# Key attention of a four-layer network: 32-row score tiles, queries spread by ScalarE, value products on 64x32 parts of the array

**Profiler page.** One profiled execution on the slowest core, in us unless ns is written; L12 is line 12 of the kernel. 1 busy time (PEld: TensorE's weight loads), 2 busy tenths in 40 slices (PEclk: granted clock), 3 DMA queues, 4 the chain that ended last, 5 costly groups with the idle time before them and its releaser, 6 DMA issues. The chain is left out here.

```text
span 2047.5 us, 42138 instructions
## 1 busy us (share of the span) xinstructions
PE 1486.3 (73%) x13310; PEld 1208.9 (59%) x13310; DVE 1260.1 (62%) x3518; ACT 697.3 (34%) x1705; POOL 583.2 (28%) x1089
## 2 busy tenths in 40 slices
PE   6999799997699962039994999961069936557564
PEld 3777478886477751039983999941058725445353
DVE  5888499885888865014442766653011149969896
ACT  2666334332566630012221554420023312223232
POOL 4555210011111021720007554023710067311221
PEclk9999899999799975569996999965579967768578
DMA  4112000000000000137761111000157711000001
GB/s 150 49 49 52 18 1 0 0 0 1 19 23 21 20 4 9 51 107 204 204 174 43 41 36 31 18 1 22 51 146 200 192 42 40 7 24 19 1 1 41
DMA packets 109033, 108.09 MB, mean 53 GB/s; under 512 B 12656, under 2 KB 88432, under 8 KB 108784
## 3 DMA queue, kind: packets, MB, share of 16 engines
q1 hardware_dynamic: 100720, 89.74, 16.1%
q0 software_dynamic: 8192, 16.79, 2.9%
HBM read 81.32 MB, written 25.17 MB: 52 GB/s over the span
## 5 line engine op out<-in xcount | busy, mean ns | idle before, releaser
L2249 DVE COPY e_xT<-e_pX 128x256 f32<-128x256 f32 x72 | 30.6, 424 | 316.8 <-PE e_pX L2310 316.8
L2310 PE MATMUL e_pX<-W,e_rows 128*128 128x128 f32 x144 | 28.7, 282 | 213.8 <-DMA e_rows<-slots_in 212.6
L2321 PE MATMUL e_H<-e_xT,e_w_up 128*128 128x256 f32 x736 | 173.9, 384 | 1.0 <-DMA e_w_up<-in_f_dram 1.0
L2321 PEld LDWEIGHTS e_H<-e_xT,e_w_up 128*128 128x128 f32 x736 | 136.4, 193 | 17.7 <-DVE e_xT L2249 1.4
L2310 PEld LDWEIGHTS e_pX<-W,e_rows 128*128 128x128 f32 x144 | 18.4, 145 | 216.2 <-DMA e_rows<-slots_in 216.0
L2331 PEld LDWEIGHTS e_pY<-e_w_down,e_h 128*128 128x128 f32 x992 | 119.5, 192 | 25.3 <-issue 17.2
L2331 PE MATMUL e_pY<-e_w_down,e_h 128*128 128x128 f32 x992 | 124.8, 277 | 12.4 <-ACT e_h L2298 11.3
L765 PEld LDWEIGHTS f_pZ<-f_Pr,f_vsp 128*128 128x128 f32 x1024 | 119.2, 192 | 3.0 <-issue 1.1
L765 PE MATMUL f_pZ<-f_Pr,f_vsp 128*128 128x64 f32 x1024 | 117.9, 273 | 0.0
L2170 POOL DMA_INDIRECT slots_in<-R,r_put x96 | 92.2, 960 | 57.1 <-issue 28.9
L428 DVE TENSOR_REDUCE a_mx<-a_S 128x8 f32<-128x1024 f32 x64 | 78.1, 1220 | 30.7 <-PE a_S L513 30.5
(11 more groups left out here) (418 smaller groups left out, 4332.5 us busy)
## 6 DMA issues: line engine op xcount, KB each, us to landing
e_w_up<-in_f_dram SPq DMA_DIRECT2D x40, 384.0 KB, 3.6
e_w_down<-in_f_dram SPq DMA_DIRECT2D x32, 322.0 KB, 3.0
e_rows<-slots_in SPq DMA_DIRECT2D x72, 128.0 KB, 2.9
slots_out<-e_y SPq DMA_DIRECT2D x72, 128.0 KB, 3.6
e_w_up<-in_f_dram SPq DMA_DIRECT2D x32, 256.0 KB, 3.7
e_w_down<-in_f_dram SPq DMA_DIRECT2D x40, 192.0 KB, 3.2
slots_in<-Y SPq DMA_DIRECT2D x32, 160.0 KB, 2.5
a_cK<-in_ctxT_dram SPq DMA_DIRECT2D x64, 64.0 KB, 1.8
```

The costliest lines, as they stand in the source:

```text
L2321: i = nc.tensor.matmul(H[:, banks * p + b, CHUNK * c:CHUNK * (c + 1)], up[:, p, at:at + P], xT[:, p, :], start=True, stop=True)
```

**Starting point.**

| what | before |
|---|---|
| time, median of 3 runs | 2054.62 us (2052.76 to 2059.99) |
| profiled execution, its own time | 2049.46 us |
| its span | 2047.5 us |
| TensorE busy over the span | 1486.3 us (73%) |
| VectorE busy | 1260.1 us (62%) |
| ScalarE busy | 697.3 us (34%) |
| GpSimd busy | 583.2 us (28%) |

**Reference program.**

```python
def _layernorm(x, axis=-1, eps=1e-05): ...
def _L0_ffn_ref(x, Wq, Wk, Wv, Wo, Wff):
    HEADS = 16
    EPS = 1e-12
    ...
    q = split_heads(x @ Wq)
    k = split_heads(x @ Wk)
    v = split_heads(x @ Wv)
    scores = jnp.einsum('bqd,bkd->bkq', q, k) / jnp.sqrt(jnp.asarray(D, x.dtype))
    attn = jax.nn.softmax(scores, axis=-1)
    out = jnp.einsum('bkq,bkv->bqv', attn, v)
    z = out.reshape(B, H, S, dh).transpose(0, 2, 1, 3).reshape(B, S, L)
    z = z @ Wo
    z = _l2_normalize(z)
    z = z @ Wff
    z = _l2_normalize(z)
    z = jax.nn.gelu(z, approximate=False)
    return z
...
x = x + _L0_xattn_ref(_layernorm(x, axis=-1), ctx_1024, ...)
x = x + _L0_ffn_ref(_layernorm(x, axis=-1), L0_ffn_Wq, L0_ffn_Wk, L0_ffn_Wv, L0_ffn_Wo, L0_ffn_Wff)
x = x + _L1_xattn_ref(ctx_1024, _layernorm(x, axis=-1), ...)
...
```

**Patch.**

- Queries, keys and values are projected by three products of 128x128 instead of one and eight smaller ones; ScalarE copies all three into a ring of 8 tiles (`qkv`).
- ScalarE spreads the queries over 4 heads with a mask as its scale, four instructions a tile; before, VectorE did it over 8 heads. There is no block-diagonal key tile.
- The scores of a tile come from 8 products of 32 rows, 64 keys and 256 columns, in place of 2 of 128 rows and 512 columns; the score tile takes the same four banks, each half full.
- The scaled V goes by one VectorE instruction into a padded tile, and the value products are 32, each of 64 rows and 32 columns of weights, in place of 16 with 128x128 weights.
- The output product is one instead of two; ScalarE, not VectorE, keeps its second half.
- The exponentials have 6 buffers instead of 2, the lags go up to 11 instead of 9, the steps stand in another order, and the stage is written out without a loop.

Lines taken out are those of the functions above, and are left out here.

```diff
@@ -574,39 +574,33 @@
...
 def key_attention0_stage(net):
...
     nc, X, w = net.nc, net.X, net.w
     SCALE = D ** -0.5
...
+    SG, HG, RING, DEPTH = 4, 4, 8, 6
     with ExitStack() as ctx:
         sb, ps, sem = opener(net, ctx, "f0")
         xn = sb("xn", [P, 2, D])
         xT = sb("xT", [P, 2, P])
...
+        qkv = sb("qkv", [P, RING, 3, P])
+        spread = sb("spread", [P, 2, 2, HG, T])
+        Pr = sb("Pr", [P, DEPTH, HEADS, T])
         mx = sb("mx", [P, 2, HEADS])
         sums = sb("sums", [P, 2, HEADS])
...
+        rden = sb("rden", [P, 2, HEADS, 1])
+        V = sb("V", [P, 2, SG, 160])
+        zT = sb("zT", [P, 2, P])
+        wow = sb("wow", [P, 2 * D])
         junk = sb("junk", [P, D])
...
+        S = ps("S", [P, 2, 2, 512])
+        pA = ps("pA", [P, 512])
+        pZ = ps("pZ", [P, 2, 512])
+        pY = ps("pY", [P, 512])
         s_zero = sem("zero")
...
+        s_xt, s_xts, s_proj, s_qkv = sem("xt"), sem("xt_out"), sem("proj"), sem("qkv")
+        s_spread = sem("spread")
         s_S, s_mx, s_sub, s_exp, s_sum = sem("scores"), sem("max"), sem("sub"), sem("exp"), sem("sum")
         s_rd, s_vs, s_z, s_zt, s_y = sem("rden"), sem("v_out"), sem("z"), sem("zt"), sem("y")
...
+        s_sq, s_wz, s_wzs = sem("squares"), sem("wowff"), sem("wowff_out")
         ln = LayerNorm(net, sb, sem, xn, s_xt)
         block = ctx.enter_context(nc.Block())
...
@@ -617,168 +611,145 @@
         @block.gpsimd
         def _(pool):
             ln.setup(pool)
...
+            nc.gpsimd.memset(V[:], 0.0).then_inc(s_zero, 1)
...
+            pipeline(pool, NT, [(1, lambda u, p: ln.pool_rstd(pool, u, p))],
+                     straight=True)
...
         @block.vector
         def _(dve):
...
+            def softmax(half):
                 def fn(u, p):
...
+                    Sg = S[:, half, :, 0:256].rearrange("p r (h k) -> p r h k", k=T)
+                    top = mx[:, p].rearrange("p (r u h) -> p r u h", r=2, u=2)[:, :, half]
+                    out = Pr[:, u % DEPTH].rearrange("p (r u h) k -> p r u h k", r=2, u=2)[:, :, half]
+                    dve.wait_ge(s_S, 2 * u + half + 1)
+                    nc.vector.tensor_reduce(top, Sg, AX, ALU.max).then_inc(s_mx, 1)
+                    dve.wait_ge(s_mx, 2 * u + half + 1)
+                    free(dve, s_z, u, bufs=DEPTH)
+                    free(dve, s_sum, u, bufs=DEPTH)
+                    nc.vector.tensor_tensor(out, Sg, top.unsqueeze(3).broadcast_to([P, 2, HG, T]),
                                             ALU.subtract).then_inc(s_sub, 1)
                 return fn
...
             def divide_v(u, p):
                 done(dve, s_exp, u)
...
+                free(dve, s_rd, u)
+                nc.vector.tensor_reduce(sums[:, p, :], Pr[:, u % DEPTH], AX, ALU.add).then_inc(s_sum, 1)
                 done(dve, s_sum, u)
                 free(dve, s_vs, u)
...
+                nc.vector.reciprocal(rden[:, p, :, 0], sums[:, p, :]).then_inc(s_rd, 1)
                 done(dve, s_rd, u)
                 free(dve, s_z, u)
...
+                dst = V[:, p].rearrange("p g (h c) -> p g h c", c=40)[:, :, :, 0:8]
+                nc.vector.tensor_tensor(dst, qkv[:, u % RING, 2].rearrange("p (g h c) -> p g h c", g=SG, h=HG),
+                                        rden[:, p].rearrange("p (g h) c -> p g h c", g=SG).broadcast_to([P, SG, HG, 8]),
+                                        ALU.mult).then_inc(s_vs, 1)
...
+            dve.wait_ge(s_zero, 1)
             dve.wait_ge(s_wz, 1)
...
+            nc.vector.tensor_copy(wow[:, D:2 * D], pA[:, 0:D]).then_inc(s_wzs, 1)
+            nc.vector.tensor_copy(wow[:, 0:D], w("f0_wo")).then_inc(s_wzs, 1)
+            pipeline(dve, NT, [(2, lambda u, p: ln.vector_apply(dve, u, p)), (5, softmax(0)), (5, softmax(1)),
+                               (1, lambda u, p: ln.vector_moments(dve, u, p)),
+                               (0, lambda u, p: ln.vector_stats(dve, u, p)), (7, divide_v)], straight=True)
...
         @block.scalar
         def _(act):
...
             def take_xt(u, p):
                 done(act, s_xt, u)
                 free(act, s_proj, u)
...
+                nc.scalar.activation(xT[:, p, :], pA[:, 384:512], ACT.Copy).then_inc(s_xts, 1)
...
+            def take_qkv(u, p):
                 done(act, s_proj, u)
+                free(act, s_S, u, bufs=RING, per=2)
+                free(act, s_vs, u, bufs=RING)
+                nc.scalar.activation(qkv[:, u % RING].rearrange("p a t -> p (a t)"), pA[:, 0:384], ACT.Copy
+                                     ).then_inc(s_qkv, 1)
...
+            def spread_q(u, p):
+                done(act, s_qkv, u)
                 free(act, s_S, u, per=2)
...
+                for j in range(HG):
+                    i = nc.scalar.activation(spread[:, p, :, j, :],
+                                             qkv[:, u % RING, 0].rearrange("p (b t) -> p b t", b=2), ACT.Copy,
+                                             scale=w("mask4")[:, j:j + 1])
+                i.then_inc(s_spread, 1)
...
             def exps(u, p):
                 done(act, s_sub, u, per=2)
...
+                nc.scalar.activation(Pr[:, u % DEPTH], Pr[:, u % DEPTH], ACT.Exp, scale=SCALE).then_inc(s_exp, 1)
...
             def take_z(u, p):
                 done(act, s_z, u)
                 free(act, s_y, u)
...
+                nc.scalar.activation(zT[:, p].rearrange("p (b t) -> p b t", b=2), pZ[:, :, 0:T], ACT.Copy
+                                     ).then_inc(s_zt, 1)
...
             def squares(u, p):
...
+                done(act, s_y, u)
+                nc.scalar.activation(junk[:, :], pY[:, 0:D], ACT.Square,
+                                     accum_out=net.norms[:, 0, u:u + 1]).then_inc(s_sq, 1)
+                nc.scalar.activation(net.Y[:, u, :], pY[:, D:2 * D], ACT.Copy).then_inc(s_sq, 1)
...
+            pipeline(act, NT, [(10, take_z), (6, exps), (3, take_qkv), (4, spread_q), (11, squares), (2, take_xt)],
+                     straight=True)
...
         @block.tensor
         def _(pe):
...
+            nc.tensor.matmul(pA[:, 0:D], w("f0_woT"), w("f0_wff"), start=True, stop=True).then_inc(s_wz, 1)
...
             def transpose_x(u, p):
                 done(pe, ln.s_xn, u)
                 free(pe, s_xts, u, bufs=1)
...
+                free(pe, s_qkv, u, bufs=1)
+                nc.tensor.transpose(pA[:, 384:512], xn[:, p, :], w("ident")).then_inc(s_xt, 1)
...
             def project(u, p):
                 done(pe, s_xts, u)
...
+                free(pe, s_qkv, u, bufs=1)
+                nc.tensor.matmul(pA[:, 0:128], w("f0_wq"), xT[:, p, :], start=True, stop=True)
+                nc.tensor.matmul(pA[:, 128:256], w("f0_wk"), xT[:, p, :], start=True, stop=True)
+                nc.tensor.matmul(pA[:, 256:384], xT[:, p, :], w("f0_wv"), start=True, stop=True
+                                 ).then_inc(s_proj, 1)
...
+            def scores(half):
                 def fn(u, p):
...
+                    if half == 0:
+                        done(pe, s_spread, u)
+                    if u > 0:
+                        pe.wait_ge(s_sub, 2 * u + half - 1)
+                    for b in range(2):
+                        for r in range(2):
+                            at = 64 * r + 32 * half
+                            rows = slice(at, at + 32)
+                            i = nc.tensor.matmul(S[64 * b:64 * b + 64, half, r, 0:256],
+                                                 qkv[rows, u % RING, 1, T * b:T * b + T],
+                                                 spread[rows, p, b].rearrange("p h t -> p (h t)"),
+                                                 start=True, stop=True)
+                    i.then_inc(s_S, 1)
                 return fn
...
+            def product_v(u, p):
+                done(pe, s_vs, u)
+                free(pe, s_zt, u, bufs=1)
+                for j in range(HG):
+                    for g in range(SG):
+                        for b in range(2):
+                            rows = slice(64 * b, 64 * b + 64)
+                            i = nc.tensor.matmul(pZ[32 * g:32 * g + 32, b, 0:T], V[rows, p, g, 32 * j:32 * j + 32],
+                                                 Pr[rows, u % DEPTH, HG * g + j, :], start=j == 0, stop=j == HG - 1)
+                i.then_inc(s_z, 1)
...
             def output(u, p):
                 done(pe, s_zt, u)
...
+                free(pe, s_sq, u, bufs=1, per=2)
+                nc.tensor.matmul(pY[:, 0:256], zT[:, p, :], wow[:, :], start=True, stop=True).then_inc(s_y, 1)
...
             pe.wait_ge(s_wzs, 2)
...
+            pipeline(pe, NT, [(5, scores(0)), (3, project), (11, output), (5, scores(1)), (2, transpose_x), (9, product_v)],
+                     straight=True)
...
```

More of the change, by code:

```diff
@@ L585, in key_attention0_stage @@
     SCALE = D ** -0.5
-    RUN = P + 8
+    SG, HG, RING, DEPTH = 4, 4, 8, 6
     with ExitStack() as ctx:
@@ L590, in key_attention0_stage @@
         xT = sb("xT", [P, 2, P])
```

(100 more changed lines are left out.)

**Predicted.** TensorE and VectorE were taken to bound key attention together; both near 5.2 us plus waits gave 5.4 a tile instead of 7.35, 32 x 1.95 = 62 us saved, so 1992 us, 1970 to 2020 in 8 of 10 cases.

**Effect.** The kernel now needs 3.5% less time.

The kernel after takes 1981.58 us (median of 4 runs, 1980.1 to 1986.54) against 2053.69 us for the kernel before (2051.29 to 2059.99): a ratio of 0.9648, 95% interval 0.9627 to 0.9669, 72 us less. The profiled execution took 1981.9 us, its span is 1980.0 us.

The account below looks back on a forecast made before the run.

Parts of the forecast that it names:

- TensorE's term: TensorE's work per key attention tile: value records 3.68 to about 2.2 us, output product 1.03 halved, scores about 2.2.
- VectorE's term: VectorE's work per key attention tile: 6.57 us less query spreading (1.28) and second output copy (0.29), about 5.0.
- A tile costs 7.35 us.: Key attention before the change: one VectorE step starts at 400.63 and again at 407.98 us, so 7.35 us a tile.
- Both engines have to shrink for the stage to shrink: Key attention, steady part before: TensorE busy 25.00 of 25 us, VectorE 22.33, so both must shrink.
- VectorE falls to about 5.0 us a tile.: Key attention: VectorE's busy share falls from 6.57 us a tile to about 5.0, ScalarE taking the work over.
- TensorE falls to 5.35 us a tile.: Key attention: 7.35 less 1.5 (value records) less 0.5 (output product), scores and projections about level, leaves 5.35 us.
- 5.4 us a tile, 62 us saved.: Key attention: both engines near 5.2 us with in-order waits give 5.4 a tile; 32 x 1.95 = 62 us saved.
- What the stage loses the end loses.: Nothing runs beside key attention, so the whole time falls by as much as the stage, 62 us.
- The filling of the longer pipeline stays about as before.: Key attention: filling the longer pipeline was taken to cost about as before; no size was given.
- The strongest way to be slower: Key attention: 64 value records at 0.115 us take 7.4, tile near 11, time near 2170; chance of slower 0.06.

**Why the prediction was right, and where its sum was off.**

The main cause is that TensorE and VectorE both shrank in the one stage where both had been nearly full. Of 25 us before, TensorE was busy 25.00 and VectorE 22.33; a tile took 7.45 to 7.61 us. After, a tile takes 4.90 us, VectorE is busy 24.31 of 25, and the stage fell from 258.7 to 178.2 us. Relieving either engine alone showed that it takes both: with the query spreading moved from VectorE to ScalarE and nothing else, the tile stayed at 7.53 us and the stage grew by 4 us; with half of TensorE's value products left out and nothing else, the tile stopped at 6.87 us, where VectorE was busy 23.67 of 25, and the stage lost 16.5 us. The whole change gave 80.5. The deeper buffers, the new order of the steps and the stage written out without a loop are part of it, and no run tries them by themselves. An estimate of their share: VectorE's time without work was 0.37 us a tile in the run with half of the value products, with the old buffers, and 0.14 in the kernel after; the difference over 31 tiles is about 7 us of the 80.5.

The forecast of 1992 us within 1970 to 2020 and of a faster kernel held: 1981.58 us were measured. That the number came so near is in part luck. TensorE's term was 1.7 us a tile too high, but the tile moved by only 0.5, because VectorE's term, which was nearly right, stood just under it; and the end lost 8 us less than the stage.

- **"A tile costs 7.35 us."** A little low: it was read from two starts of one step, and the row sums came every 7.53 us on average. From there to 4.90 is 2.63 us a tile, where 1.95 were forecast.
- **"Both engines have to shrink for the stage to shrink."** Right in the main, by the two runs just told: VectorE's relief alone gave nothing, TensorE's alone a fifth.
- **"VectorE falls to about 5.0 us a tile."** Right, a little high: 24.31/25 x 4.90 is 4.76. The estimate subtracted the spreading (1.28) and the copy (0.29) from 6.57 and left out the scaling of V, which went from 0.59 us in two instructions to 0.29 in one. ScalarE, which took the spreading over, had the room: it is busy 17.59 of 25 us.
- **"TensorE falls to 5.35 us a tile."** This is the term that was mis-sized: in a tile at full clock TensorE is busy 3.67 us, and in the run with 0.97 us of idle products added it is busy 4.48, which leaves 3.5. The value products were put at 2.2 us and take 0.86; the scores were put at 2.2, near the 1.88 that they took before, so that nothing was taken off for them, and they take two times 0.66. With these two put right the sum is 5.35 - 1.34 - 0.56 = 3.45. Both were scaled from attention 0 at so much per record, from value records that stream 128 columns over four parts of the array (0.034 us each) and from score records of 512 columns on row strips of full width (0.28 each). Here the value records stream 64 columns over eight parts, the score records 256 over four, and they cost 0.013 and 0.08 us; how much of this is the columns and how much the parts, no run separates. The order has a large share for the value products: the 64 records took 0.86 us in rotation and 2.40 us when four products in a row used the same part and the same output. The Trainium skill, "TensorE: Matmul & The Clock Gate", Part 3 on packing small matmuls, says that products on different positions of the array run at the same time. The trace agrees with it in these two numbers, though the shared output is not ruled out as a cause.
- **"5.4 us a tile, 62 us saved."** With TensorE so far below, VectorE sets the tile, at 4.90. Put 0.68 us of spreading back on VectorE and a tile takes 5.50; take 0.93 us of sums off it and a tile takes 4.07; give TensorE 0.97 us more and it stays at 4.90. The mean tile also was 7.29 us before and 4.73 after, filling and draining included, which is 2.56 x 31 = 79 us.
- **"What the stage loses the end loses."** Nearly: the stage lost 80.5 us and the whole time 72. In the two traces the stage began 3.2 us later after the change and the code behind it took 9.8 us longer. That code took 1547 to 1559 us in eight traces, whatever the stage was, so the runs show no cause in the change for this difference, and it stays open.
- **"The filling of the longer pipeline stays about as before."** Right: from the stage's start to the first row sums 25.4 us instead of 23.0, from the last row sums to the next stage 6.1 instead of 9.9.
- **The strongest way to be slower, that the small products do not overlap.** It was priced too high: with four products in a row on the same part the value records took 0.0375 us each, not 0.115, and the tile 5.07 us.
- **Not foreseen: the clock.** TensorE, no longer full, was granted 0.73 to 0.93 instead of 1.00. That cost about 3 us, four long tiles; with idle products that kept TensorE busy the clock was 1.00 and every steady tile 4.90 us, but the stage only 1 us shorter.

**What to carry to other kernels.**

Where two engines are both nearly full, size both terms; the gain is what the larger of the two that remain allows, and a relief of one alone was worth nothing or a fifth here. Do not price small products by a cost per instruction of another shape or order: the same 64 records cost 0.86 us in rotation over eight parts of the array and 2.40 us part by part. When one engine stops being the limit, look at what it will be at half its clock before the next relief: here TensorE needs 3.5 to 3.7 us a tile at full clock, but 6.07 at half, which is already more than VectorE's 4.90.

**What the runs showed of the hardware.**

TensorE's granted clock is at one of two levels, 1.2 or 2.4 GHz, and the shares between them in the stretches of the kernel after are time spent at both: cut into pieces of 2 us, the stretch of 300 to 325 us, 0.76 on average, has 0.50 in each piece from 300 to 308 and 1.00 in each from 310 to 318. With VectorE pacing and TensorE waiting in every tile the clock was granted at 0.73 to 0.93; with 0.97 us of idle products a tile it was 1.00 over the steady part, and with the value products stretched to 2.40 us too. The half clock makes its own limit: in the run with the short row sums TensorE was full at 25.00 of 25 us with the clock at 0.50, three tiles took 6.06 to 6.07 us, and once the clock was up they took 4.07. Attention 0 ends before the changed stage begins, and its end moved between 241.3 and 245.0 us in the eight traces without any change of its code; in the kernel after, the clock over 225 to 244.6 us was 0.83, where before it was 1.00 over 225 to 241.4.
